# Four edge arrays loaded in four pieces each in place of two, in the setup of a graph kernel

**Profiler page.** How to read it: one execution, slowest core, us unless ns; L and a number is a source line. 1 busy time by engine, 2 the same in 40 slices (tenths; PEclk the granted TensorE clock), 3 DMA queues, 4 the chain that set the end, 5 groups by cost and what they waited for, 6 DMA issues and landing times. The chain is left out here.

```text
span 5709.5 us, 67954 instructions
## 1 busy us (share of the span) xinstructions
PE 4142.4 (73%) x19769; PEld 3142.0 (55%) x19769; DVE 2438.6 (43%) x4746; ACT 1163.7 (20%) x2671; POOL 2168.6 (38%) x2090
## 2 busy tenths in 40 slices
PE   5788884654816666799976999455559999555668
PEld 2555553443614444599975888333437677334445
DVE  4577778877234444356655000421223222212244
ACT  1233330001220000232322444100004333000023
POOL 0566654554436666000000210466650000566621
PEclk9888887996958888899986999677779999777789
DMA  2677874530743223210012998233330000233310
GB/s 77 208 243 241 250 215 151 162 98 23 235 128 88 85 86 86 86 38 8 7 41 82 336 323 281 89 88 93 87 97 26 1 1 16 75 91 88 91 37 23
DMA packets 375879, 639.34 MB, mean 112 GB/s; under 512 B 73053, under 2 KB 270072, under 8 KB 375424
## 3 DMA queue, kind: packets, MB, share of 16 engines
q1 hardware_dynamic: 275262, 342.97, 18.4%
q0 software_dynamic: 100288, 292.14, 17.6%
HBM read 526.37 MB, written 108.57 MB: 111 GB/s over the span
## 5 line engine op out<-in xcount | busy, mean ns | idle before, releaser
L2554 PE MATMUL sum_ps<-gathered_rows,hit 128*125 (+1 forms) x3328 | 1061.5, 477 | 842.0 <-issue 561.2
L2468 POOL DMA_INDIRECT gathered_rows<-k_table,index x1176 | 1160.8, 987 | 1281.1 <-ACT index L2457 717.6
L2554 PEld LDWEIGHTS sum_ps<-gathered_rows,hit 128*125 128x125 f32 (+1 forms) x3328 | 744.9, 235 | 1158.0 <-issue 1033.1
L97 POOL DMA_INDIRECT rows_all<-kv_table,src_of_visit x416 | 448.5, 1078 | 310.6 <-issue 135.5
L2538 DVE TENSOR_TENSOR node_sums<-node_sums,sum_ps 125x256 f32 x244 | 102.3, 419 | 918.0 <-DMA composed<-in_L_gnn_b 495.7
L2457 ACT ACTIVATE index<-src_of_chunk 128x4 int32<-128x4 int32 x294 | 59.2, 205 | 1647.0 <-DMA gathered_rows<-k_table,index 1581.1
L777 PE MATMUL ps_q<-q,hit_t 125*128 x832 | 322.5, 473 | 5.9 <-issue 5.2
L1057 PE MATMUL ps_sum<-summand,hit 128*125 128x261 f32 x832 | 211.6, 397 | 147.1 <-DVE odd_sums L1017 123.2
L2538 DVE TENSOR_TENSOR window_sums<-window_sums,sum_ps 126x256 f32 x344 | 144.8, 421 | 348.2 <-PE sum_ps L2554 183.0
L2762 PE MATMUL qk_ps<-window_sums,composed 128*128 128x126 f32 (+1 forms) x2400 | 292.1, 279 | 0.0
L1996 DVE TENSOR_TENSOR y<-out_ps,b 128x256 f32<-128x256 f32 x120 | 50.9, 424 | 551.2 <-PE out_ps L1895 464.0
(11 more groups left out here) (478 smaller groups left out, 6714.6 us busy)
## 6 DMA issues: line engine op xcount, KB each, us to landing
w<-in_L_ffn_W SPq DMA_DIRECT2D x112, 1024.0 KB
v_kept<-rows_all SPq DMA_DIRECT2D x104, 512.0 KB
v_rows<-v_kept SPq DMA_DIRECT2D x104, 512.0 KB, 3.6
gathered_rows<-k_table,index POOLq DMA_INDIRECT x1176
w<-in_L_ffn_w SPq DMA_DIRECT2D x64, 256.0 KB
b<-in_L_ffn_b SPq DMA_DIRECT2D x88, 128.0 KB
y_slots<-y SPq DMA_DIRECT2D x32, 256.0 KB
y_slots<-y SPq DMA_DIRECT2D x56, 128.0 KB
```

What stands on the lines that cost most here:

```text
L97: pool.indirect_dma_start(env.ring[:, k % KEPT_RING, i, :], None, env.kv_table, bass.IndirectOffsetOnAxis(env.src_of_visit[:, k * VB + i:k ...
L2468: pool.indirect_dma_start(self.rows[:, (q % SLOTS) * CHUNKS + c, :], None, self.table, bass.IndirectOffsetOnAxis(self.index[:, q % SLOTS, ...
L2554: mm = pe.matmul(sum_ps[0:rows, k % banks, 0:D], hit[:, g % (lead + 1), i * chunks + c, :], gather.rows[:, ds(first[i] + c, 1), :].rearran ...
```

**Old kernel.**

- time, median of 3 runs: 5332.52 us
- lowest and highest run: 5324.86 and 5332.82 us
- span of the profiled execution: 5709.5 us
- its mean granted TensorE clock: 0.855
- busy share PE, DVE, ACT, POOL: 73%, 43%, 20%, 38%
- first row of work of the second stage: 78.27 us

**Task.**

```python
x = normal((3125, 256), float32)
src = randint((50000,), 0, 3125);  dst = randint((50000,), 0, 3125)
o = argsort(dst, stable=True);     src, dst = src[o], dst[o]
edge_type_6 = randint((50000,), 0, 6);  edge_type_64 = randint((50000,), 0, 64)
...
# each graph layer: messages of the edges, summed by destination node
tgt.at[idx].add(src)
```

**Patch.** Each array's load becomes four pieces: 96 rows, one to a partition; the 97th row as four rows of 128 numbers to one partition; the two whole rows of the rest; and its last 80 numbers. The four large pieces are issued first, then the three small pieces of each array. VectorE waits for sixteen transfers in place of eight. The bytes and their places in `rows_i` are the same.

```diff
--- before.py
+++ after.py
@@ -221,12 +221,19 @@
             def _(sp):
                 sp.wait_ge(rows_cleared, 2)
                 full = E // (CHUNKS * CH)
+                most = full // 16 * 16
                 rest = E - full * CHUNKS * CH
+                whole = rest // CH
                 for j, name in enumerate(names):
-                    sp.dma_start(rows_i[0:full, j], a[name][0:full * CHUNKS * CH].rearrange(
+                    sp.dma_start(rows_i[0:most, j], a[name][0:most * CHUNKS * CH].rearrange(
                         "(p c e) -> p c e", c=CHUNKS, e=CH)).then_inc(rows_landed, 16)
-                    sp.dma_start(rows_i[full:full + 1, j].rearrange("p c e -> p (c e)")[:, 0:rest],
-                                 a[name][E - rest:E].rearrange("(p e) -> p e", p=1)).then_inc(rows_landed, 16)
+                for j, name in enumerate(names):
+                    sp.dma_start(rows_i[most:full, j], a[name][most * CHUNKS * CH:full * CHUNKS * CH].rearrange(
+                        "(p c e) -> p c e", c=CHUNKS, e=CH)).then_inc(rows_landed, 16)
+                    sp.dma_start(rows_i[full:full + 1, j, 0:whole, :], a[name][full * CHUNKS * CH:full * CHUNKS * CH + whole * CH].rearrange(
+                        "(p c e) -> p c e", p=1, e=CH)).then_inc(rows_landed, 16)
+                    sp.dma_start(rows_i[full:full + 1, j, whole, 0:rest - whole * CH],
+                                 a[name][E - rest + whole * CH:E].rearrange("(p e) -> p e", p=1)).then_inc(rows_landed, 16)
                 sp.dma_start(env.x[:], a["x"].rearrange("(t p) d -> p t d", p=P)).then_inc(x_landed, 16)
                 sp.wait_ge(read, 2)
                 sp.dma_start(env.quad_key_kept, quad_key[:]).then_inc(kept, 16)
@@ -275,7 +282,7 @@
                                             op0=ALU.mult, op1=ALU.add))
                 done(v.tensor_scalar(ring_row[:, 1:2], ring_row[:, 0:1], 2.0, None, ALU.add))
 
-                v.wait_ge(rows_landed, 16 * 8)
+                v.wait_ge(rows_landed, 16 * 16)
                 done(v.tensor_copy(rows_f[:, 0], rows_i[:, 0]))
                 done(v.tensor_reduce(unit_max[4][:], rows_f[:, 0], AX.X, ALU.max))
                 done(v.tensor_reduce(unit_max[2][:], unit_max[4][:].rearrange("p (u c) -> p u c", c=2), AX.X, ALU.max))
```

**Estimate beforehand.** Setup was taken as bound by one-engine edge loads, then x and the store behind it: next stage near 49 to 51 us instead of 78.40, 27 to 29 us less, 28 taken, giving 5304 us, 8 times in 10 between 5293 and 5317.

**After the run.** The kernel now needs 0.6% less time.

The changed kernel takes 5304.39 us, median of 6 runs (5294.22 to 5312.13); the kernel before took 5336.24 us in 6 runs (5324.86 to 5343.83). The ratio is 0.994, 95% interval 0.9925 to 0.9955, so 24 to 40 us are gained, 31.85 by the medians.

What follows compares the result with a forecast made beforehand.

Steps and rivals of the forecast that it cites:

- VectorE waits for the edges and starts when they land: In setup: VectorE idles 29.93 us for the last edge load; the last piece lands near 11 us in place of 37.93.
- the queue is held by the transfer ahead, not by the small pieces themselves: Setup's load queue: the tail behind each later array waits 7.68 us for its 97-row load; sixteen issues end near 8.5 us.
- The strongest case against: Setup's load queue: each one-partition piece itself costs 7.7 us, twelve take 92 us, kernel near 5395 us; slower given 0.04.
- the gain reaches the end of the program: Whole kernel: stages end at barriers, so a microsecond off setup comes off the end; 28 us taken.
- the store of `quad_key` would end the stage: End of setup: store held behind x until about 42 us, then 7 us more; next stage near 49 to 51 us.
- the 7 us that had followed the store's release: End of setup: time from the store's release at 71.45 us to the next stage at 78.40, kept for the changed kernel.
- the time would be 5304 us: Whole kernel: 5304 us, 8 times in 10 between 5293 and 5317; faster by over 0.2% given 0.89.
- x matters as a second bound: In setup: x, issued at about 8.5 us in place of 28.25, takes about 30 us and is in by about 42.

**Why the prediction was right.**

The main cause of the gain is the number of DMA engines that load the edge arrays. Loads of 97 rows moved at a share of 0.07 and 25 GB/s, which is one engine of sixteen; loads of 96 rows moved at 0.96 and 278 GB/s, which is all of them. With the 97 rows put back in one piece, and all else of the change kept, the kernel took 5336.91 us, what it took before (ratio 0.9998); with the rows split 96 and 1 in the kernel before, and nothing else, it took 5302.72 us, as fast as the whole change (5304.39).

The Trainium skill, "DMA: Bandwidth & Descriptors", in the section "Why a DMA increments its semaphore by 16 and not by 1", says that a DMA uses the largest number of engines, up to sixteen, that divides the slowest dimension above one of both its access patterns. The traces agree: 97 rows gave a share of 0.07 (one engine), x with 125 partitions 0.34 (five), 91 rows 0.77 to 0.79 (thirteen would be 0.81), and 96 rows 0.96.

**That VectorE waits for the edges and starts when they land: right.** It started at 9.15 us in place of 37.93; 11 was predicted. With the 97 rows put back in one piece it started at 39.18 us, so 30.0 us came off here.

**That the queue is held by the transfer ahead, not by the small pieces themselves: right.** The strongest case against was that a one-row piece costs the queue 7.7 us, which would have made the kernel slower. Where 96-row loads are ahead, every issue of the edge loads took under 0.5 us. With the four large loads first but of 97 rows each, the hold moved to the third large load, and the last six small pieces cost 0.25 us each.

**That the gain reaches the end of the program: right.** The second stage started at 45.57 us against 75.68 with the 97 rows put back in one piece, 30.1 us earlier, and the medians of those two kernels differ by 32.5 us (5336.91 and 5304.39). The 2.4 us between are within the spread of the runs.

**That the store of `quad_key` would end the stage: wrong, and the term that put the second stage 3 to 5 us too late.** The prediction had the store held until x was in, at 42 us, and added the 7 us that had followed the store's release, for a second stage at 49 to 51 us. Those 7 us were not the store's. In the kernel before it was let go at 71.45 us, before x was in; x's last bytes moved at about 77.3 us, and SyncE stood 5.8 us at its wait for x after the store had landed. The sum thus counted the last 5.9 us of x twice, and it never worked out when VectorE's own chain would end. That chain took 35.6 to 35.9 us from its first cast to its last copy, in the kernel before, with the 97 rows put back and in the changed kernel; from the predicted start at 11 us it gives a second stage at about 47.4 us. In the changed kernel the store's issue at 35.37 us took 0.36 us, x was in at about 39.8 us, and VectorE's chain, done at 44.94 us, ended the stage, with the second stage at 45.57.

That x came last in the profile of the kernel before, 4.7 us behind VectorE, most likely belonged to that long execution. With the 97 rows put back in one piece, in an execution of 5344.36 us, x took about 43.3 us from issue to last bytes in place of 49 (30.43 to 73.7 us, and 28.25 to 77.3), while VectorE's chain took as long as before, and the chain ended the stage (75.05 us, next stage at 75.68). That kernel also issues its loads in another order, which was not tried apart from this.

**That the time would be 5304 us: closer than the working, in part by luck.** The gain was forecast at 28 us and measured at 31.85 (24 to 40). The forecast was taken off the 5332.52 us of three runs, and the six runs beside the changed kernel gave 5336.24 us; the two differences, 3.85 and 3.72 us, cancelled, and 5304.39 us was measured. The 28 us were themselves helped: they were counted from a second stage at 78.40 us, in the long profiled execution, and with the 97 rows put back it began at 75.68, so 2.7 us of the lateness forecast for the changed kernel cancelled there.

**That x matters as a second bound: right.** x is the next thing behind VectorE's chain, by about 5 us. With x issued at 23.60 us in place of 8.12, and the edges as fast as in the changed kernel, the second stage began at 55.77 us, 10.2 us later, and the kernel took 5317.3 us. The prediction had x in at about 42 us; it was in at about 39.8. Both the edges and x had to come earlier, and one shape of load had delayed both.

**What to carry to other kernels.**

Look at the DMA share of a load before looking at its bytes: a share of 0.06 to 0.07 is one engine of sixteen, and 97 rows, which no number from 2 to 16 divides, gave that here. Split off the odd rows so that a large number up to sixteen divides the rest: with 96 rows VectorE started at 9.15 us, and with 91 = 7 x 13 rows at 9.51. When the issue of a small transfer takes long, look at the transfer ahead of it first: here holds of 7.5 to 8 us went away when the loads ahead ran on sixteen engines.

Do not carry a wait at the end of a stage over to the changed kernel before asking which of the things that end the stage it belonged to, and work out the end of each of the others.

**What was not expected of the hardware.**

The queue was let go before the long load ahead of it had ended, and behind x by the same time in three runs. The store of `quad_key`, issued behind x, was held until 71.45 us in the kernel before, 67.84 us with the 97 rows put back and 48.63 us with x late; x's last bytes moved at about 77.3, 73.7 and 54.6 us, so the hold ended 5.8 to 6.0 us ahead each time. In the changed kernel x ends at about 39.8 us, which by the same lead puts the release near 34 us, before the store was issued at 35.37, and it was not held. The lead is not the same for every load: in the kernel before, x could be issued at 28.25 us, 9.7 us before the last 97-row load let VectorE start. What lies behind these leads was not tried.

Loads on one engine also slowed the five-engine load of x behind them. With the 97 rows put back, x was issued at 30.43 us while the edges were still coming in until 39 us, and the share of both together stayed at 0.34 or near it, five engines, so they shared one. x had five engines until about 61 us; then two went on (share 0.14, 44 GB/s at 62 to 64 us), and from 70 us one alone, at 0.07 and 23 GB/s, until about 73.7 us. In the changed kernel x came in at 0.34 until 38 us and took about 31.7 us from issue to last bytes in place of 43.3. The edges were in its way for 8.6 us, which would be the larger part of those 11.6 us; that was not tried by itself, nor why a second engine was late too.
